# Grouped convolution on 32x32 parts of the TensorE array, with its input regrouped by DMA

## The chip, the cores and the metric

The program runs on all 8 cores of one Trainium2 chip (trn2). Each core does an eighth of the batch and writes its own part of the output; the cores exchange nothing. The metric is the device time in microseconds of the slowest core.

## The reference, cut to what matters

The kernel is one transformer-like block on x of shape 64 x 32 x 512 (batch, channel, feature), in f32:

```python
x = x + attention(dynamic_channel_mix(x, cond), Wq, Wc, Wk, Wv, Wo)
x = x + ffn(conv(x, cond), W, b, A, Bm, Wr)

def conv(x, c):      # 32 channels in, 32 out, 4 groups of 8, 9 taps along the 512 features
    out = lax.conv_general_dilated(x, weight, window_strides=(1,), padding=[(4, 4)],
                                   dimension_numbers=('NCH', 'OIH', 'NCH'), feature_group_count=4)
    return out + (c @ c_weight.T)[:, :, None] + bias[None, :, None]

def ffn(x):          # 512 -> 512, and 4 experts of rank 8 mixed by a softmax gate
    gates = softmax(x @ Wr.T)
    return x @ W.T + b + sum_e(2 * gates_e * (x @ A_e.T) @ Bm_e.T)
```

The change touches the convolution only. Its input is x1, the sum after the attention; its output feeds the feed-forward part.

## The kernel before, in words

A core has 8 of the 64 batches. They are worked in two halves, t = 0 and t = 1, of NB = 4 batches each; 4 batches by C = 32 channels fill the P = 128 partitions. The 512 features are held by phase: feature 4m + p stands at column p * 128 + m, so there are NP = 4 phases of M = 128 columns, and a convolution of 9 taps becomes sums over 3 shifts d of m and over phases p (in) and q (out).

There is no planner. Each engine's block is a hand-written list of calls in a fixed order, and every hand-over is a semaphore; an engine does its list strictly in order. Around the change the list of TensorE is: `attention_out_low(0)`, `attention_out_high(1)`, `attention_out_rest(1)`, `turn_phases(0)`, `attention_out_low(1)`, `convolve(0, first two batches)`, `turn_phases(1)`, the rest of `convolve(0)`, `convolve(1)`, and then the feed-forward matmuls. The names that matter:

- `attention_out_high`, `_rest`, `_low` (L461, L467, L472): 4 matmuls each of 128x512 that make the attention's output in the PSUM bank `ps_x(t)`, out of split weights and activations (high part, low part). `attention_low(t)` (DVE, L710) makes the low part that the last of the three needs.
- `first_residual(t)` (DVE, L716): x1 = `ps_x` + x. The tile x1 is called `k_rot` in the profile, since the two share memory, and `out_sb` is called `q_rot`.
- `lay_bias(t)` (DVE, L727) writes the convolution's bias into the same PSUM bank, onto which the convolution adds.
- `turn_phases(t)` (TensorE, L482): 16 matmuls of 32x32 with 128 columns, which move x1 from (batch, channel) rows to (phase, channel) rows in four PSUM banks. `phase_rows(t)` copies them to SBUF as `x1_ph` (`x_ph` in the profile): two batches on ACT (L895), two on DVE (L722).
- `convolve(t, batches)` (TensorE, L495): for each batch and shift d one matmul of the full 128x128 array with 128 columns, `x1_ph` against the weights `wconv` (128 x 384, most of it zeros, since each channel meets 8 of the 32). That is 12 for a half. Every f32 matmul stands in the profile as two records, as do its weight loads, so 24 matmuls are x48.
- `conv_high(t)` (ACT, L899) and `conv_low(t)` (DVE, L732) split the result into two parts, `conv_hi` and `conv_lo`, for the feed-forward matmuls.
- `feed_forward_first/rest/low(t, n)` (L505, L511, L516): 4 matmuls each, with 292 columns for n = 0 (outputs 0 to 255, 4 gate columns and 32 LoRA columns) and 256 columns for n = 1. First needs `conv_hi`, rest needs `conv_hi` and `wf_lo`, low needs `conv_lo`.
- The gate: once `feed_forward_low(t, 0)` is done, DVE and ACT work in turn through `gate_max` (L737), `gate_exp` (L908), `gate` (L741 to L746), `low_high` (L903) and `low_rest` (L752). Then TensorE turns the result in `lora_turn(t)` (L524), `low_copy` (ACT, L913) takes it to SBUF, and `lora(t, n)` (L532) adds it to the outputs. DVE's list has `conv_low(0)`, `conv_low(1)`, `gate_max(0)`, `gate(0)`, `low_rest(0)`, then the same three of t = 1.
- `second_residual` (DVE, L765) makes the output and two queues store it (L268 and L917).
- `keep_clock(acc, n)` (L276): n bf16 matmuls of 128x512 on constants, into a bank that is overwritten later. Before the change it is used in the first 10 us only.
- SP issues `val_blk<-val` (L264), eight transfers inside SBUF from 32 partitions, of 68 KB each in 128 runs of 544 bytes; the profile shows them at 18 to 30 us.
- ACT splits the feed-forward weights (`wf_hi`, L937) and POOL makes their low part (`wf_lo`, L1015) in the same stretch.

Of the kernel before, what the change touches and what calls it, by code (L numbers as in the profile page):

```python
# [10 lines left out]
P = 128  # L11
# [15 lines left out]
TAPS = 9  # L27
E, R = 4, 8
# [11 lines left out]
LATE = {"wconv": 3 * P}  # L40
FH = F // 2
OUTER = {"half_0": FH, "gates": GW, "half_1": FH}

BATCHES_ACT, BATCHES_DVE = slice(0, 2), slice(2, NB)
# [10 lines left out]
def build(nc, first, condition, mixing, x_tok, latent_w, wq, tables, wo, late, wf, wlora, out):  # L56
# [10 lines left out]
    with ctx:  # L67

# [72 lines left out]
        wo_raw = sb("wo_raw", [P, NC, F])  # L141
        conv_hi, conv_lo = sb("conv_hi", [P, T, NP, P], f32r), sb("conv_lo", [P, T, NP, P], f32r)
# [35 lines left out]
        def conv_columns(t): return ps_y(t).rearrange("m (b q o) -> m b q o", b=NB, q=NP)  # L178
        def in_batches(a, t): return a[:, t, :, :].rearrange("m q (b o) -> m b q o", o=C)
# [11 lines left out]
        def ps_logit(t): return ps_logits(t)[:, 0:KMIX]  # L191
# [36 lines left out]
        att_hi_ready, att_lo_ready, rows_dve, rows_act, conv_hi_ready, conv_lo_ready = (  # L228
            sem("att_hi_ready"), sem("att_lo_ready"), sem("rows_dve"), sem("rows_act"), sem("conv_hi_ready"),
            sem("conv_lo_ready"))  # L230
        low_hi_ready, low_lo_ready = sem("low_hi_ready"), sem("low_lo_ready")
        phases_mm, bias_laid = sem("phases_mm"), sem("bias_laid")
# [6 lines left out]

        def by_phase_from(batches): return ps[:, 2 * batches.start:2 * batches.start + 2, 0:M]  # L240
        def by_phase_to(t, batches): return x1_ph[:, t, batches, 1:M + 1]

        @block.sync
        def _(sp):
# [27 lines left out]
        def _(pe):  # L272
# [202 lines left out]
            def turn_phases(t):  # L475

                pe.wait_ge(x1_ready, t + 1)
                pe.wait_ge(att_lo_ready, T)
                for b in range(NB):
                    tok = slice(C * b, C * b + C)  # L480
                    for p in range(NP):
                        mm = pe.matmul(bank(b // 2, b % 2)[C * p:C * p + C, 0:M], table("ident")[tok, tok],  # L482
                                       x1[tok, t, p * M:(p + 1) * M], start=True, stop=True)
                mm.then_inc(phases_mm, 1)

            def convolve(t, batches):
# [3 lines left out]
                pe.wait_ge(rows_dve, t + 1)  # L490
                pe.wait_ge(rows_act, t + 1)
                pe.wait_ge(bias_laid, t + 1)
                for b in batches:
                    for d in range(3):
                        mm = pe.matmul(ps_y(t)[:, b * P:(b + 1) * P], x1_ph[:, t, b, d:d + M], wconv[:, d, :],  # L495
                                       start=False, stop=(d == 2), skip_group_check=True)
                if batches[-1] == NB - 1:
                    mm.then_inc(y_mm, 1)
# [91 lines left out]
            feed_forward_first(0, 1)  # L590
# [13 lines left out]
        def _(dve):  # L604
# [113 lines left out]
            def phase_rows(t):  # L718
                dve.wait_ge(phases_mm, t + 1)
                if t == 0:  # L720
                    dve.wait_ge(edges_cleared, 1)
                dve.tensor_copy(by_phase_to(t, BATCHES_DVE), by_phase_from(BATCHES_DVE)).then_inc(rows_dve, 1)  # L722

            def lay_bias(t):

                dve.wait_ge(x1_ready, t + 1)
                dve.tensor_copy(ps_y(t).rearrange("m (b q o) -> m b q o", b=NB, q=NP),  # L727
                                conv_bias[:, NB * t:NB * t + NB, :].unsqueeze(2).to_broadcast([P, NB, NP, C])).then_inc(bias_laid, 1)

            def conv_low(t):  # L730
                dve.wait_ge(conv_hi_ready, t + 1)
                dve.tensor_tensor(in_batches(conv_lo, t), conv_columns(t), in_batches(conv_hi, t).bitcast(f32), ALU.subtract)\  # L732
                   .then_inc(conv_lo_ready, 1)
# [97 lines left out]
        def _(act):  # L831
# [59 lines left out]
            def phase_rows(t):  # L891
                act.wait_ge(phases_mm, t + 1)
                if t == 0:
                    act.wait_ge(edges_cleared, 1)
                act.activation(by_phase_to(t, BATCHES_ACT), by_phase_from(BATCHES_ACT), ACT.Copy).then_inc(rows_act, 1)  # L895

            def conv_high(t):
                act.wait_ge(y_mm, t + 1)
                act.activation(in_batches(conv_hi, t), conv_columns(t), ACT.Copy).then_inc(conv_hi_ready, 1)  # L899
# [249 lines left out]
```

## Time and profile before

| what | value |
|---|---|
| median of the two runs shown | 59.57 us (57.73 and 61.4) |
| time of the profiled execution | 58.13 us |
| its span, slowest core (core 5) | 56.3 us |
| spans of the eight cores | 55.4 to 56.3 us |
| granted TensorE clock, every core | 1.00 |
| TensorE matmul busy in that span | 51.7 us (92%) |

The span runs from a core's first instruction to its last; the time of the execution is 1.8 us longer. Times below are microseconds from the start of the span of core 5.

### The profile page before, as it was taken

Reading aid. Unit: us, or ns where it says so; the run is one execution under the profiler, and the core shown is the slowest. Engines: PE = TensorE matmul, PEld = TensorE weight load, DVE = VectorE, ACT = ScalarE, POOL = GpSimd, SP = SyncE. Lnnn points to the kernel's source line nnn. Section 1 sums busy time; section 2 is a strip of 40 time slices with the busy share of each in tenths; the row PEclk is TensorE's granted clock in tenths of the full one; section 3 lists DMA queues with packets and bytes.
Section 4 is the critical chain, followed back from the end, with each engine's and each line's share of the span. In section 5 each row is a group of like instructions: output and inputs, shape, how many; then the busy total and the mean of one; then the engine's idle time right before and its main releaser. Section 6 shows DMA issues by size and latency. Waiting matters only on the chain.

```text
span 56.3 us, 1544 instructions; the slowest of 8 cores (55.4 to 56.3 us)
## 1 busy us (share of the span) xinstructions
PE 51.7 (92%) x640; PEld 39.9 (71%) x640; DVE 31.3 (56%) x72; ACT 30.3 (54%) x68; POOL 25.8 (46%) x27
## 2 busy tenths in 40 slices
PE   4969999999999999999989999999999999999910
PEld 2317583999747785687666777786798999999900
DVE  2000239589599694199999342676396323447530
ACT  1801681144798999999988970194602404243100
POOL 6905104999659999579660017039950000000000
PEclk9999999999999999999999999999999999999999
DMA  0695899999999977400350000000000000000342
GB/s 0 145 137 145 235 386 408 218 257 283 331 296 338 340 241 123 104 18 12 90 113 12 0 0 0 0 0 12 0 0 0 0 12 0 0 0 0 105 173 95
DMA packets 3431, 6.52 MB, mean 116 GB/s; under 512 B 382, under 2 KB 2430, under 8 KB 3168
## 3 DMA queue, kind: packets, MB, share of 16 engines
q1 hardware_dynamic: 2992, 6.09, 38.7%
q10 hardware_dynamic: 432, 0.33, 1.8%
q8 instruction: 5, 0.08, 0.5%
q14 instruction: 2, 0.02, 0.1%
HBM read 5.34 MB, written 0.52 MB: 104 GB/s over the span
## 4 chain that ended last, share of the span: by engine, by line
PE 80%; ACT 7%; DMA 6%; DVE 1%; issue 1%; ACTq 0%
PE ps L495 10%; DMA first_sb<-in_first 6%; PE ps L472 4%; PE ps L461 4%; PE ps L505 4%; PE ps L511 4%; PE ps L467 4%; PE ps L516 4%; PE ps L328 4%; PE ps L433 3%; PE ps L309 3%; PE ps L334 3%; PE ps L407 3%; PE ps L446 2%; PE ps L276 2%; PE ps L294 2%
## 5 line engine op out<-in xcount | busy, mean ns | idle before, releaser
L1015 POOL TENSOR_TENSOR wf_lo<-wf_raw,wf_hi 128x548 fp32r<-128x548 f32 x4 | 5.4, 1367 | 7.2 <-ACT wf_hi L937 7.2
L1019 POOL TENSOR_TENSOR wo_lo<-wo_raw,wo_hi 128x512 fp32r<-128x512 f32 x4 | 5.1, 1283 | 1.5 <-ACT wo_hi L941 1.5
L495 PEld LDWEIGHTS ps<-late_sb,x_ph 128*128 128x128 f32 x48 | 5.6, 192 | 0.3 <-issue 0.2
L495 PE MATMUL ps<-late_sb,x_ph 128*128 128x128 f32 x48 | 5.8, 277 | 0.0
L1040 POOL TENSOR_TENSOR wq_lo<-wq_sb,wq_hi 128x512 fp32r<-128x512 f32 x4 | 5.0, 1288 | 1.1 <-ACT wq_hi L937 1.1
L276 PE MATMUL ps<-const-bfloat16-1.0 128*128 128x512 bf16 (+1 forms) x10 | 4.6, 606 | 0.8 <-PEq L1141 0.8
L865 ACT ACTIVATE k_blk<-ps,mixing_sb 128x512 f32<-128x512 f32 x8 | 4.9, 724 | 0.0
L1035 POOL MEMSET val_blk<- 128x4352 f32 x1 | 3.7, 3720 | 0.0
L607 DVE COPY mid_rows<-mid 128x256 f32<-128x256 f32 x1 | 0.3, 294 | 5.3 <-ACT mid L928 5.3
L276 PEld LDWEIGHTS ps<-const-bfloat16-1.0 128*128 128x128 bf16 x10 | 1.3, 140 | 2.5 <-issue 2.4
L732 DVE TENSOR_TENSOR conv_lo<-ps,conv_hi 128x512 fp32r<-128x512 f32 x2 | 1.4, 692 | 2.9 <-ACT conv_hi L899 2.9
L433 PE MATMUL ps<-tables_sb,prob 128*128 128x128 f32 x16 | 2.6, 287 | 0.3 <-ACT prob L880 0.3
L899 ACT ACTIVATE conv_hi<-ps 128x512 fp32r<-128x512 f32 x2 | 1.2, 598 | 3.1 <-PE ps L495 3.1
L511 PE MATMUL ps<-wf_lo,conv_hi 128*128 128x292 f32 (+1 forms) x16 | 2.9, 300 | 0.0
L694 DVE TENSOR_TENSOR prob<-ps,s_max 128x512 f32<-128x512 f32 x4 | 2.8, 691 | 0.1
L446 PE MATMUL ps<-val_blk,prob_t 128*32 128x68 f32 x128 | 2.7, 224 | 0.1
L672 DVE TENSOR_TENSOR q_rot<-ps,latent_sb 128x512 f32<-128x512 f32 x2 | 1.4, 690 | 2.5 <-PE ps L363 2.0
L505 PE MATMUL ps<-wf_hi,conv_hi 128*128 128x292 f32 (+1 forms) x16 | 2.8, 296 | 0.0
L889 ACT ACTIVATE att_hi<-ps 128x512 fp32r<-128x512 f32 x2 | 1.2, 598 | 2.9 <-PE ps L453 2.9
L446 PEld LDWEIGHTS ps<-val_blk,prob_t 128*32 128x32 f32 x128 | 2.0, 108 | 0.9 <-issue 0.5
L690 DVE TENSOR_REDUCE s_max<-ps 128x16 f32<-128x512 f32 x4 | 2.7, 679 | 0.0
L516 PE MATMUL ps<-wf_hi,conv_lo 128*128 128x292 f32 (+1 forms) x16 | 2.7, 289 | 0.0
(135 smaller groups left out, 128.9 us busy)
## 6 DMA issues: line engine op xcount, KB each, us to landing
wf_raw<-in_wf SPq DMA_DIRECT2D x1, 1096.0 KB, 17.5
wq_sb<-in_wq SPq DMA_DIRECT2D x2, 512.0 KB, 9.7
wo_raw<-in_wo SPq DMA_DIRECT2D x1, 1024.0 KB, 14.4
val_blk<-val SPq DMA_DIRECT2D x8, 68.0 KB, 2.8
latent_sb<-in_latent_w SPq DMA_DIRECT2D x1, 528.0 KB, 7.7
x_in<-in_x_tok SPq DMA_DIRECT2D x1, 512.0 KB, 6.6
tables_sb<-in_tables SPq DMA_DIRECT2D x1, 320.0 KB, 11.1
out<-q_rot SPq DMA_DIRECT2D x2, 128.0 KB, 1.8
```

Source lines behind the costliest of these rows:

```text
L276: pe.matmul(acc[:, 0:width], busy[:, 0:P], busy[:, 0:width], start=True, stop=True)
L433: mm = pe.transpose(ps_prob(t, half)[:, c * P:(c + 1) * P], prob[:, t, slots, :].rearrange("p h k -> p (h k)"), table("ident"))
L446: mm = pe.matmul(ps_att(t, half)[tok, c * HH * DV:(c + 1) * HH * DV], prob_t[:, t, half, c, tok], val_blk[:, t, b, :, quad * DV:(quad + 1) ...
L495: mm = pe.matmul(ps_y(t)[:, b * P:(b + 1) * P], x1_ph[:, t, b, d:d + M], wconv[:, d, :], start=False, stop=(d == 2), skip_group_check=True)
L505: pe.matmul(ps_outer(t, n), conv_hi[:, t, q, :], wf_hi[:, q, outer_columns(n)], start=(q == 0), stop=False)
L511: pe.matmul(ps_outer(t, n), conv_hi[:, t, q, :], wf_lo[:, q, outer_columns(n)], start=False, stop=False)
L516: mm = pe.matmul(ps_outer(t, n), conv_lo[:, t, q, :], wf_hi[:, q, outer_columns(n)], start=False, stop=(n == 0 and q == NP - 1))
L865: act.activation(k_blk[:, t, e, :, :].rearrange("p c n -> p (c n)"), ps_tk(t), ACT.Copy, scale=mixing_part("quarter")[:, e:e + 1]).then_in ...
L1015: pool.tensor_tensor(lo[:, n, :], raw[:, n, :], hi[:, n, :].bitcast(f32), ALU.subtract).then_inc(lo_ready, 1)
L1019: pool.tensor_tensor(wo_lo[:, c, :], wo_raw[:, c, :], wo_hi[:, c, :].bitcast(f32), ALU.subtract)\
L1035: pool.memset(val_blk[:, :, :, :, :], 0.0).then_inc(blocks_cleared, 1)
L1040: pool.tensor_tensor(wq_lo[:, q, :], wq_sb[:, q, :], wq_hi[:, q, :].bitcast(f32), ALU.subtract).then_inc(wq_lo_ready, 1)
```

## The change

`turn_phases` and `phase_rows` go. x1 is regrouped by DMA instead: for each half four transfers inside SBUF, one for each batch, of 32 rows of 2,048 bytes each into 128 partitions of 512 bytes (64 KB). SP issues those of batches 0 and 2, ACT those of 1 and 3, each after a wait for x1. The rows of `x1_ph` are then in the order (channel, phase), so a group of 8 channels with its 4 phases is 32 neighbouring rows.

`convolve(t)` works by groups: for each pair of batches, shift d, group g and batch b one matmul of 32x32 with 128 columns, 48 for a half, with the result as rows (batch, phase and channel of the group) in four PSUM banks, one for each group. ACT and DVE copy two banks each to SBUF (`conv_rows`, in the memory of `hid`, free by then), and `turn_conv(t)` turns the four 128x128 blocks onto the laid bias. Bias, `conv_high` and `conv_low` take the new column order (phase, batch, channel), which is contiguous. The weights `wconv` shrink from 128 x 384 to 128 x 96.

In the lists: TensorE does `convolve(0)`, two fillers, `turn_conv(0)`, two fillers, `feed_forward_first(0, 0)`, `convolve(1)`, the rest of (0, 0), `turn_conv(1)`, `feed_forward_first(0, 1)`, and then the (1, 0) matmuls. DVE does `first_residual(0)` ahead of `attention_low(1)`. On ACT the issues of half 0 stand between the third and the fourth `wf_hi`, and those of half 1 ahead of `conv_rows_copy(0)`.

```diff
-LATE = {"wconv": 3 * P}
+LATE = {"wconv": 3 * NP * GROUP}
...
+        conv_rows = hid
...
+        def ps_y_group(t, g): return ps_y(t).rearrange("m (q b g o) -> m g b q o", q=NP, b=NB, g=GROUPS)[:, g, :, :, :]
+        PAIRS = (slice(1, 3), slice(5, 7))
+        def ps_conv(g): return ps[:, PAIRS[g // 2].start + g % 2, 0:M]
+        def ps_conv_pair(n): return ps[:, PAIRS[n], 0:M]
...
+        def x1_of(t, b): return x1[C * b:C * b + C, t, :].rearrange("c (p m) -> c p m", p=NP)
+        def x1_ph_of(t, b): return x1_ph[:, t, b, 1:M + 1]
...
+            for t in range(T):
+                sp.wait_ge(x1_ready, t + 1)
+                if t == 0:
+                    sp.wait_ge(edges_cleared, 1)
+                for b in range(0, NB, 2):
+                    sp.dma_start(x1_ph_of(t, b), x1_of(t, b)).then_inc(x_regrouped[t][b], 16)
...
-            def turn_phases(t):
...
+            def convolve(t):
...
+                else:
+                    pe.wait_ge(rows_act, t)
+                    pe.wait_ge(rows_dve, t)
+                for first in range(0, NB, 2):
+                    batches = range(first, first + 2)
+                    for b in batches:
+                        pe.wait_ge(x_regrouped[t][b], 16)
+                    for d in range(3):
+                        for g in range(GROUPS):
+                            rows = slice(C * g, C * g + C)
+                            for b in batches:
+                                mm = pe.matmul(ps_conv(g)[C * b:C * b + C, :], wconv[rows, d, :], x1_ph[rows, t, b, d:d + M],
+                                               start=(d == 0), stop=(d == 2))
+                mm.then_inc(c_mm, 1)
+
+            def turn_conv(t):
+
                 pe.wait_ge(bias_laid, t + 1)
...
+                for n, copied in enumerate((rows_act, rows_dve)):
+                    pe.wait_ge(copied, t + 1)
+                    for g in range(GROUPS // 2 * n, GROUPS // 2 * (n + 1)):
+                        mm = pe.matmul(ps_y_group(t, g), conv_rows[:, t, g, :],
+                                       table("ident").rearrange("p (b q o) -> p b q o", b=NB, q=NP),
+                                       start=False, stop=(g == GROUPS - 1), is_transpose=True, skip_group_check=True)
+                mm.then_inc(y_mm, 1)
...
-            turn_phases(0)
             attention_out_low(1)
-            convolve(0, range(0, 2))
-            turn_phases(1)
-            convolve(0, range(2, NB))
-            convolve(1, range(NB))
+            convolve(0)
+            keep_clock(bank(0, A), 2)
+            turn_conv(0)
+            keep_clock(bank(0, A), 2)
             feed_forward_first(0, 0)
+            convolve(1)
             feed_forward_rest(0, 0)
             feed_forward_low(0, 0)
+            turn_conv(1)
+            feed_forward_first(0, 1)
             feed_forward_first(1, 0)
             feed_forward_rest(1, 0)
             feed_forward_low(1, 0)
-            feed_forward_first(0, 1)
             lora_turn(0)
...
             attention_low(0)
+            first_residual(0)
             attention_low(1)
-            first_residual(0)
             lay_bias(0)
-            phase_rows(0)
             first_residual(1)
             lay_bias(1)
-            phase_rows(1)
+            conv_rows_copy(0)
+            conv_low(0)
             lora_rest()
-            conv_low(0)
+            conv_rows_copy(1)
             conv_low(1)
...
+            def regroup(t):
+                act.wait_ge(x1_ready, t + 1)
...
+                for b in range(1, NB, 2):
+                    act.dma_start(x1_ph_of(t, b), x1_of(t, b)).then_inc(x_regrouped[t][b], 16)
...
-            weight_high(wf_raw, wf_hi, wf_hi_ready, range(1, NP))
-            phase_rows(0)
+            weight_high(wf_raw, wf_hi, wf_hi_ready, range(1, 3))
+            regroup(0)
+            weight_high(wf_raw, wf_hi, wf_hi_ready, range(3, NP))
             act.wait_ge(wlora_in, 16)
             act.activation(wlora_sb[:, :], wlora_raw[:, :], ACT.Copy).then_inc(wlora_hi_ready, 1)
-            phase_rows(1)
+            regroup(1)
+            conv_rows_copy(0)
             conv_high(0)
+            conv_rows_copy(1)
             conv_high(1)
```

## Rows read from the trace of the kernel before

**Rows 1.** The page: its first line and the busy time of each engine.
```profile
span 56.3 us, 1544 instructions; the slowest of 8 cores (55.4 to 56.3 us)
PE 51.7 (92%) x640; PEld 39.9 (71%) x640; DVE 31.3 (56%) x72; ACT 30.3 (54%) x68; POOL 25.8 (46%) x27
```

**Rows 2.** The chain that ended last: start us, us, what; from 36 us on.
```profile
36.33 1.07 PE ps L472 x4
...
38.33 0.91 PE ps L467 x4
39.24 0.43 PE ps L482 x32
39.67 1.13 PE ps L472 x4
40.80 1.34 PE ps L495 x12
...
42.57 4.21 PE ps L495 x36
46.78 0.54 PE ps L505 x4
...
50.51 0.11 PE ps L524
...
53.77 0.42 DVE q_rot L765
```

**Rows 3.** Timeline, ACT and DVE (start us, us, engine, line; idle before in brackets).
```profile
36.86 1.75 ACT L937 ACTIVATE wf_hi<-wf_raw 128x548 fp32r<-128x548 f32 x3
...
40.84 0.69 DVE L716 TENSOR_TENSOR k_rot<-ps,x_in 128x512 f32<-128x512 f32 x1 [0.55 <-PE ps L472]
...
42.75 0.38 ACT L895 ACTIVATE x_ph<-ps 128x256 f32<-128x256 f32 x1 [1.99 <-PE ps L482]
```

**Rows 4.** Timeline: four 128x128 turns and the ACT copy behind them.
```profile
35.73 0.60 PE L453 MATMUL ps<-tables_sb,att 128*128 128x128 f32 x4
...
36.37 0.60 ACT L889 ACTIVATE att_hi<-ps 128x512 fp32r<-128x512 f32 x1 [2.91 <-PE ps L453]
```

**Rows 5.** Timeline, DVE: the second conv_low and the gate of half 0.
```profile
47.45 0.69 DVE L732 TENSOR_TENSOR conv_lo<-ps,conv_hi 128x512 fp32r<-128x512 f32 x1 [1.99 <-ACT conv_hi L899]
...
48.43 0.16 DVE L737 TENSOR_REDUCE g_max<-ps 128x1 f32<-128x4 f32 x1 [0.29 <-PE ps L516]
...
49.99 0.19 DVE L752 TENSOR_TENSOR low_parts<-low,low_parts 128x32 fp32r<-128x32 f32 x1 [0.32 <-ACT low_parts L903]
```

**Rows 6.** Matmuls on parts of the array: timeline pieces; one L422, ns min/median/max.
```profile
26.35 1.15 PE L422 MATMUL ps<-k_blk,q_t 64*32 64x128 f32 x64
...
39.17 0.50 PE L482 MATMUL ps<-k_rot,tables_sb 32*32 32x128 f32 x32
...
L422 PE MATMUL ps<-k_blk,q_t x128: 266/269/294, 23.7 to 27.2; 64*32 64x128 f32 x128
```

**Rows 7.** DMA: issue ns min/median/max, landing, of core 5, core 6; a stretch; stores.
```profile
L264 SPq DMA_DIRECT2D val_blk<-val x4: 585/587/588, 26.0 to 27.9; - x4
...
DMA to landing us min/median/max: 2.1/2.1/2.4
...
L264 SPq DMA_DIRECT2D val_blk<-val x4: 586/713/1682, 25.0 to 27.2; - x4
...
DMA to landing us min/median/max: 2.3/3.1/4.5
...
27.00:30.00 3.00, 2.62 (x92) 1.84 (x77) 2.93 (x5) 2.74 (x6) 1.53 (x2) 1.00 0.42 96
...
L917 ACTq DMA_DIRECT2D out<-q_rot x2: 338/346/353, 52.5 to 54.2; - x2
...
DMA to landing us min/median/max: 1.7/1.8/1.8
```

**Rows 8.** Timeline: three fillers early in the span.
```profile
8.66 1.49 PE L276 MATMUL ps<-const-bfloat16-1.0 128*128 128x512 bf16 x3
```

More of the change, by code:

```diff
@@ L27 @@
 TAPS = 9
+GROUP = 8
+GROUPS = C // GROUP
 E, R = 4, 8
@@ L227, in build @@
             sem("o_mm"), sem("att_ready"), sem("att_turned"), sem("x_mm"), sem("x1_ready"))
-        att_hi_ready, att_lo_ready, rows_dve, rows_act, conv_hi_ready, conv_lo_ready = (
-            sem("att_hi_ready"), sem("att_lo_ready"), sem("rows_dve"), sem("rows_act"), sem("conv_hi_ready"),
-            sem("conv_lo_ready"))
+        att_hi_ready, att_lo_ready, conv_hi_ready, conv_lo_ready = (
+            sem("att_hi_ready"), sem("att_lo_ready"), sem("conv_hi_ready"), sem("conv_lo_ready"))
+        x_regrouped = [[sem(f"x_regrouped_{t}_{b}") for b in range(NB)] for t in range(T)]
+        c_mm, rows_act, rows_dve = sem("c_mm"), sem("rows_act"), sem("rows_dve")
         low_hi_ready, low_lo_ready = sem("low_hi_ready"), sem("low_lo_ready")
-        phases_mm, bias_laid = sem("phases_mm"), sem("bias_laid")
+        bias_laid = sem("bias_laid")
         y_mm, g_mm, z_mm = sem("y_mm"), sem("g_mm"), sem("z_mm")
@@ L473, in attention_out_low @@
                 mm.then_inc(x_mm, 1)
-            def turn_phases(t):
[L477 to L486, printed above, removed]
+            def convolve(t):
                 if t == 0:
@@ L489, in convolve @@
                     pe.wait_ge(edges_cleared, 1)
-                pe.wait_ge(rows_dve, t + 1)
-                pe.wait_ge(rows_act, t + 1)
-                pe.wait_ge(bias_laid, t + 1)
[L493 to L498, printed above, removed]
+                else:
[13 more added lines that the diff above has]
+            def turn_conv(t):
+                pe.wait_ge(bias_laid, t + 1)
+                for n, copied in enumerate((rows_act, rows_dve)):
[5 more added lines that the diff above has]
+                mm.then_inc(y_mm, 1)
             def feed_forward_first(t, n):
@@ L889, in attention_high, with conv_rows_copy @@
                 act.activation(att_hi[:, t, :, :].rearrange("p c n -> p (c n)"), ps_turned(t), ACT.Copy).then_inc(att_hi_ready, 1)
-            def phase_rows(t):
-                act.wait_ge(phases_mm, t + 1)
+            def regroup(t):
+                act.wait_ge(x1_ready, t + 1)
                 if t == 0:
                     act.wait_ge(edges_cleared, 1)
-                act.activation(by_phase_to(t, BATCHES_ACT), by_phase_from(BATCHES_ACT), ACT.Copy).then_inc(rows_act, 1)
+                for b in range(1, NB, 2):
+                    act.dma_start(x1_ph_of(t, b), x1_of(t, b)).then_inc(x_regrouped[t][b], 16)
+            def conv_rows_copy(t):
+                act.wait_ge(c_mm, t + 1)
+                act.activation(conv_rows[:, t, 0:GROUPS // 2, :], ps_conv_pair(0), ACT.Copy).then_inc(rows_act, 1)
             def conv_high(t):
                 act.wait_ge(y_mm, t + 1)
-                act.activation(in_batches(conv_hi, t), conv_columns(t), ACT.Copy).then_inc(conv_hi_ready, 1)
+                act.activation(whole(conv_hi, t), ps_y(t), ACT.Copy).then_inc(conv_hi_ready, 1)
             def low_high(t):
@@ L1065, in conv_blocks @@
 def conv_blocks(w):
-    group = w.shape[1]
-    out = np.zeros((NP, C, 3, NP, C), np.float32)
+    out = np.zeros((GROUPS, GROUP, NP, 3, NP, GROUP), np.float32)
     for p in range(NP):
@@ L1073, in conv_blocks @@
                 if 0 <= tap < TAPS:
-                    for o in range(C):
-                        first = o // group * group
-                        out[p, first:first + group, d, q, o] = w[o, :, tap]
-    return out.reshape(P, 3 * P)
+                    out[:, :, p, d, q, :] = w[:, :, tap].reshape(GROUPS, GROUP, GROUP).swapaxes(1, 2)
+    return out.reshape(P, 3 * NP * GROUP)
 def constants():
```

22 lines of the change are left out of this document (8 added, 14 removed).

## The prediction

> **What bounds the kernel now.** I first read the page for the busy times [rows 1]: TensorE works 51.7 of 56.3 us, no other engine over 56%. Then I read the chain that ended last [rows 2], since a share does not say what ends a stage. From 39.24 to 53.77 it is TensorE alone, with no wait in it; the last piece is a DVE addition of 0.42 and behind it a store. So up to here a microsecond taken from TensorE's list is a microsecond gained, as long as nobody else becomes late. In that chain the parts that the change replaces are two turns of 0.43 (one is shown) and 12 + 36 records of the convolution, 1.34 + 4.21 = 5.55 us, 0.116 each: 6.4 us in all. The feed-forward part begins at 46.78. The timeline [rows 5] then tells who would be late next: DVE waits 1.99 for conv_high before the second conv_low, and starts the gate of half 0 only behind that, 0.29 after it; the gate runs from 48.43 to 49.99 + 0.19 = 50.18, and TensorE meets it at 50.51 [rows 2]. That is 0.33 us of slack, the number to keep.
>
> **The new convolution.** A half has 48 matmuls, 96 records, each of 128 columns. One shift of one batch pair uses 4 row groups by 2 column groups, so 8 parts of the array. The nearest rows are L422, also 8 parts and 128 columns: 64 records in 1.15 us, less the 0.27 that one takes, is 0.88, or 0.0137 a record [rows 6]. L482 uses all 16 parts: 32 in 0.50, less the same 0.27, is 0.23, or 0.007. I take 8 parts, because the list names only two batches at a time: 96 x 0.0137 = 1.31 us of streaming per half, 0.66 per batch pair, and 0.27 more until the last result is there. The other bound is 0.67 per half. Going over to small parts and back costs TensorE time too: L482 holds the chain for 0.43 where its streaming is 0.23, and the four matmuls of L472 behind it take 1.13 where the four of the same width ahead of it, L467, take 0.91, 0.23 each [rows 2]. I count 0.4 for the round trip.
>
> **The transfers.** `val_blk` is the nearest row [rows 7]: also 32 partitions, 128 runs of 544 bytes. Its issue holds the queue for 0.59 (the next one starts 0.63 later) and it lands 2.1 after the issue starts; on core 6 the median is 3.1 and the worst 4.5. The lower bounds are the stores: 0.35 for the issue and 1.8 for the landing. Two queues issuing at once inside SBUF are not in the trace. The engines' share was 0.42 over 3 us in which four such transfers went through, 1.26 us, or 0.31 for each. I take 0.59 and 2.1, with 0.15 for the second pair.
>
> The Trainium skill ("DMA: Bandwidth & Descriptors", section "Issuing engines are not separate DMA queues") says that transfers issued by several engines run on the same 16 DMA engines and interleave, so a second queue saves only issue time. By it the four data phases stand in line behind each other: the first starts at 38.16 + 2.1 - 0.31 = 39.95 on the clock below and the last ends at 41.21 instead of 41.05, and the sum would be 58.8 instead of 58.6. No run here shows the two queues together yet.
>
> **Half 0, step by step.** The last of the attention's output matmuls for t = 0 end at 36.33 + 1.07 = 37.40 [rows 2]. DVE now does the residual first: it starts 0.04 later, as at 40.84 behind the end of L472 at 40.80 [rows 2, 3], takes 0.69, and x1(0) is there at 38.14. DVE's `attention_low(1)` follows, 38.14 to 38.8, and is hidden: TensorE wants it at 39.24, the end of the work ahead of it. ACT has two `wf_hi` of 0.58 (three take 1.75) by 38.03 [rows 3] and then waits for x1, so both queues issue at 38.16. Batches 0 and 1 land at 40.26, batches 2 and 3 at 38.16 + 0.63 + 2.1 + 0.15 = 41.05. TensorE is free at 40.1, since the turn of 0.43 and the way back of 0.2 are gone from between the two attention parts; it waits some 0.2 and then 0.1 for the second pair: 40.3 to 40.96, 41.05 to 41.71, last result 41.98.
>
> The wf_hi, the POOL work on it and the LoRA weights behind the two issues on ACT get 1.2 us later, the last wf_hi to 40.0; rest(0, 0) wants them at 46 us, so they stay hidden, and would cost only from a delay of several us. Not hidden is `regroup(1)`. x1(1) is ready at 40.21 + 0.69 = 40.9 (now 41.53), and ACT holds its two issues until 40.92 + 2 x 0.63 = 42.18; `conv_rows_copy(0)` stands behind them. Its copy is 0.38 [rows 3], to 42.57; DVE's copy of the same size starts at 42.0 and is done by then. With issues of 0.35 it would be 0.2 earlier. `turn_conv(0)` is four full turns: L453 to its copy is 0.64 [rows 4]. 42.62 + 0.64 = 43.26; conv_high 0.60 and 0.04, so `feed_forward_first(0, 0)` starts at 43.90 against 46.78 now. The four fillers, 0.23 each, fall in waits of 0.6 and 0.6 and cost nothing; without such a wait they would cost 0.9.
>
> **Half 1, and the sum.** first(0, 0) 0.54 [rows 2], convolve(1) 1.31 + 0.4 (its transfers landed by 43.8), rest and low of (0, 0) 1.08: 47.2. Its turn gives the result at 47.82, conv_high ends at 48.46, conv_low (0.69, rows 5) at 49.15. Only then may DVE start gate 0, although its matmuls were done at 47.3. The gate takes 50.18 - 48.43 = 1.75 [rows 5]: 50.90, and TensorE can go on with `lora_turn(0)` at 50.98. TensorE itself is there earlier: turn 47.64, first(0, 1) 48.1, a wait of 0.4 for conv_high(1), and the three of (1, 0) to 50.15. So it stands 0.8 us. Behind `lora_turn(0)` the list is as before: 53.77 - 50.51 = 3.26 [rows 2], during which gate 1 (1.74 after gate 0) comes 0.2 before it is wanted. The last DVE addition starts at 54.24 against 53.77.
>
> That is 0.47 us later, although TensorE does 6.4 - 2 x 1.31 - 2 x 0.44 - 0.4 = 2.5 us less. The gain goes into three waits: for the transfers, for the gate, and for the hand-over through copies and turn in front of each half. The sum stands against the profiled execution: 58.13 + 0.47 = 58.6. The median shown, 59.57, is of 57.73 and 61.4; I reckon from the profiled one, which lies near the lower.
>
> **The rivals.**
> (a) Small matmuls and issues come at their lower bounds. Each half streams in 0.67, issues are 0.35. For it: 16 parts reach 0.007 [rows 6]. Against: eight different parts at a time. Half 0 then waits for the second pair until 40.7, its result is there at 41.3, ACT's copy at 42.1, first(0, 0) starts at 43.4; half 1 is 0.64 shorter, its result comes at 46.7, 1.1 earlier than in the forecast, and so does the end: 57.5 us. Even this is 1.1% under 58.13; over 2% needs transfers faster than any row here as well.
> (b) The transfers land late (the slower side). All eight cores now wait for eight transfers each, and the slowest counts. Core 6's median of 3.1 in place of 2.25 adds 0.9 to all that follows, its worst of 4.5 adds 2.2: 59.5 to 60.8, say 60.2. It becomes over 2% slower once the second pair lands 0.7 us later than at 41.05. Against: core 5's four spread over 0.3 only.
> (c) TensorE's clock falls to 1.2 GHz in the waits of half 0. Early in the span three fillers take 1.49, 0.50 each [rows 8], where matmuls of the same 512 columns later take 0.23 [rows 2]; the granted share reads 1.00 throughout, so only durations tell. TensorE had started idle and waited much there. Half speed over the 3.6 us of streaming from convolve(0) to convolve(1) is 61 to 62 us. Against: L422 and L482 are small matmuls too, with waits of a few tenths beside them, and the 512 columns behind them keep 0.23; and the fillers stand in the two longest waits.
> (d) The change doesn't do what it says: parts of one column do not run beside each other, as four row groups write the same partitions. Then 96 records x 0.116 / 2 are 5.6 us a half in place of 1.31, 67 us. L482 does just that over four banks and overlaps [rows 6]; hardly possible.
>
> **How the numbers follow.** Forecast 0.52, with 58.0 to 59.2; (a) 0.16; (b) 0.24; (c) 0.06; (d) 0.02. 2% of 58.13 is 1.16, about what a measurement of this kernel can tell from no change: the lines are 56.97 and 59.29. Faster: half of (a), 0.08, since hand-overs may also be shorter than counted, and 0.01 of the forecast, 0.09. Slower: most of (b), 0.22, (c), (d), and 0.03 of the forecast, 0.33. Within: 0.58. The range leaves out the worst of (b) and all of (c) and (d) above and reaches past (a) below: 57.3 to 60.3.
>
> **What would show it.** Right: L482 gone; the new convolution at 0.013 to 0.015 us a record; landings of 2.1 to 2.4; `feed_forward_first(0, 0)` at about 43.9; ACT still issuing when convolve(0) is done; DVE's conv_low(1) directly ahead of the first g_max; TensorE idle some 0.8 us before `lora_turn(0)`, with DVE as the releaser, and 0.4 before first(1, 0). Wrong: first(0, 0) after 44.6 (transfers) or before 43.4 (packing); 512-column matmuls at 0.43; no wait at `lora_turn(0)`, which would put the end on TensorE's own list and the time near 57.5.

## The result, and the profile after

| | median us (lowest to highest), runs |
|---|---|
| before | 57.88 (57.46 to 62.08), 10 |
| after | 61.44 (59.37 to 61.88), 11 |
| ratio after / before, with its 95% interval | 1.0293 [1.0241, 1.0346] |

The change makes the kernel slower by 2.9%, 1.7 us of 57.88. I had forecast 58.6 us and "within 2%". The ratio compares runs of both kernels whose cores showed the full clock or nearly; in most runs of after some cores showed about 0.87, so its median lies higher than the ratio says.

The profiled execution of after took 58.8 us and looks like the forecast. That is chance: half 0's attention output was complete at 36.63 there, against 37.40 on the slowest core of before, and up to that point the two kernels do the same work. I therefore count from the end of the last `attention_out_low(0)` matmul, called A below, to the end of the last DVE addition. In before this is 16.79 to 16.82 us on all eight cores; in after it is 17.96 to 17.98 on cores 1, 3, 5, 7 and 18.38 to 18.39 on cores 0, 2, 4, 6. The even cores decide, with +1.6 us, and this agrees with the timed 1.7. (In both kernels x1(0) comes between: 0.73 behind A in after, 0.90 in before.)

The page of after, its first line and busy times, which answer to [rows 1]:
```profile
span 56.7 us, 1736 instructions; the slowest of 8 cores (56.1 to 56.8 us)
PE 48.8 (86%) x731; PEld 36.5 (64%) x732; DVE 31.1 (55%) x72; ACT 30.2 (53%) x68; POOL 25.9 (46%) x27
```
TensorE has 2.9 us less to do and the end still comes later. Where these went is in the chain that ended last, here of core 1, whose columns are those of [rows 2]:
```profile
36.66 0.70 DVE k_rot L731
...
37.38 2.54 DMA x_ph<-k_rot
...
40.05 1.58 PE ps L499 x94
41.63 0.54 PE ps L285 x2
...
42.21 0.64 PE ps L509 x4
...
42.87 0.61 ACT conv_hi L917
...
43.52 0.80 PE ps L519 x4
44.33 1.52 PE ps L499 x93
45.85 0.73 PE ps L525 x4
46.58 0.54 PE ps L530 x4
47.12 0.45 PE ps L509 x4
...
47.60 0.61 ACT conv_hi L917
...
48.23 0.69 DVE conv_lo L746
48.92 0.08 DVE g_max L750
...
50.39 0.20 DVE low_parts L765
...
50.72 0.29 PE ps L538
...
54.17 0.42 DVE q_rot L778
```
From 39.24 on the old chain was TensorE alone. The new one leaves it three times: for the transfers, for ACT's `conv_high(0)` at 42.87, and from 47.60 to 50.72 for ACT and DVE, through the split of half 1 and the whole gate. A fourth wait, for the copies of the result in front of the turn at 42.21, is filled by the fillers (L285). The 5.55 us of full-array convolution are now 1.58 and 1.52.

The timeline of the same core shows the waits themselves, in brackets (columns as in [rows 3]):
```profile
40.05 1.58 PE L499 MATMUL ps<-x_ph,late_sb 32*32 32x128 f32 x96 [0.70 <-DMA x_ph<-k_rot]
...
41.68 0.38 ACT L913 ACTIVATE hid<-ps 128x256 f32<-128x256 f32 x1 [1.66 <-PE ps L499]
...
43.52 0.80 PE L519 MATMUL ps<-wf_hi,conv_hi 128*128 128x292 f32 x4 [0.25 <-ACT conv_hi L917]
...
50.72 0.29 PE L538 MATMUL ps<-tables_sb,low_parts 128*96 128x128 f32 x1 [0.60 <-DVE low_parts L765]
```
And an even core, core 0, where the same 96 records take longer and their result comes later still, with A at 36.13:
```profile
36.16 0.69 DVE L731 TENSOR_TENSOR k_rot<-ps,x_in 128x512 f32<-128x512 f32 x1 [1.28 <-PE ps L481]
...
39.62 1.72 PE L499 MATMUL ps<-x_ph,late_sb 32*32 32x128 f32 x96 [0.77 <-DMA x_ph<-k_rot]
...
41.61 0.38 ACT L913 ACTIVATE hid<-ps 128x256 f32<-128x256 f32 x1 [1.95 <-PE ps L499]
```
From the start of the convolution to ACT's copy it is 1.99 us here against 1.63 on core 1: 0.14 more up to the end of the last record (39.62 + 1.72 = 41.34), and 0.27 from there to the copy where core 1 has 0.05.

The transfers of core 1, SP's and then ACT's, answer to [rows 7]: issue times in ns, and the landing.
```profile
L273 SPq DMA_DIRECT2D x_ph<-k_rot x4: 544/589/607, 37.4 to 40.7; - x4
...
DMA to landing us min/median/max: 2.1/2.2/2.2
...
L909 ACTq DMA_DIRECT2D x_ph<-k_rot x4: 587/690/741, 37.4 to 40.7; - x4
...
DMA to landing us min/median/max: 2.5/2.5/2.6
```

### The profile page after: what moved, and what is told of

It reads as the page before. It is cut to its first block, busy times and chain, and to the rows that moved or that the text cites. A ratio compares the mean times of both kernels' runs of the same rounds, so it can differ in the third digit from the quotient of the medians.

```text
span 56.7 us, 1736 instructions; the slowest of 8 cores (56.1 to 56.8 us)
## 1 busy us (share of the span) xinstructions
PE 48.8 (86%) x731; PEld 36.5 (64%) x732; DVE 31.1 (55%) x72; ACT 30.2 (53%) x68; POOL 25.9 (46%) x27
## 4 chain that ended last, share of the span: by engine, by line
PE 67%; ACT 12%; DVE 8%; DMA 5%; issue 3%; ACTq 0%; DVEq 0%
PE ps L499 6%; PE ps L285 5%; DMA x_ph<-k_rot 5%; PE ps L318 4%; PE ps L337 4%; PE ps L442 3%; PE ps L343 3%; PE ps L525 3%; PE ps L416 3%; PE ps L530 3%; PE ps L455 2%; PE ps L519 2%; ACT conv_hi L917 2%; ACT prob_t L897 2%; PE ps L470 2%
## 5 line engine op out<-in xcount | busy, mean ns | idle before, releaser
L285 PE MATMUL ps<-const-bfloat16-1.0 128*128 128x512 bf16 (+1 forms) x13 | 4.8, 486 | 0.9 <-PEq L1159 0.8
L499 PE MATMUL ps<-x_ph,late_sb 32*32 32x128 f32 x192 | 3.3, 272 | 0.8 <-DMA x_ph<-k_rot 0.8
L499 PEld LDWEIGHTS ps<-x_ph,late_sb 32*32 32x32 f32 x192 | 2.7, 103 | 1.4 <-issue 1.3
L955 ACT ACTIVATE wf_hi<-wf_raw 128x548 fp32r<-128x548 f32 x4 | 2.5, 655 | 1.7 <-issue 1.7
L519 PE MATMUL ps<-wf_hi,conv_hi 128*128 128x292 f32 (+1 forms) x16 | 3.0, 307 | 0.5 <-ACT conv_hi L917 0.5
L318 PE MATMUL ps<-mix_blk,x_in 128*128 128x128 f32 x16 | 2.4, 280 | 1.0 <-DVE mix_blk L654 1.0
L913 ACT ACTIVATE hid<-ps 128x256 f32<-128x256 f32 x2 | 0.8, 383 | 4.4 <-PE ps L499 4.4
L519 PEld LDWEIGHTS ps<-wf_hi,conv_hi 128*128 128x128 f32 x16 | 2.2, 189 | 1.2 <-ACT conv_hi L917 1.2
L525 PE MATMUL ps<-wf_lo,conv_hi 128*128 128x292 f32 (+1 forms) x16 | 3.0, 307 | 0.0
L318 PEld LDWEIGHTS ps<-mix_blk,x_in 128*128 128x128 f32 x16 | 2.0, 192 | 1.4 <-DVE mix_blk L654 1.4
L285 PEld LDWEIGHTS ps<-const-bfloat16-1.0 128*128 128x128 bf16 x14 | 1.4, 114 | 2.3 <-issue 2.0
```

The source lines that it names most:

```text
L285: pe.matmul(acc[:, 0:width], busy[:, 0:P], busy[:, 0:width], start=True, stop=True)
L318: mm = pe.matmul(ps_hid(t)[:, q * P:(q + 1) * P], x_in[:, t, q * M:(q + 1) * M], mix_blk[:, t, :, :].rearrange("r b o -> r (b o)"), start= ...
L499: mm = pe.matmul(ps_conv(g)[C * b:C * b + C, :], wconv[rows, d, :], x1_ph[rows, t, b, d:d + M], start=(d == 0), stop=(d == 2))
L519: pe.matmul(ps_outer(t, n), conv_hi[:, t, q, :], wf_hi[:, q, outer_columns(n)], start=(q == 0), stop=False)
L525: pe.matmul(ps_outer(t, n), conv_hi[:, t, q, :], wf_lo[:, q, outer_columns(n)], start=False, stop=False)
```

## The experiments

Ten further kernels were run, one of them twice. All times below are from A. "End" is the end of the last addition, odd / even cores where they differ, and "ratio" the timed ratio to the kernel before.

| kernel | first feed-forward matmul | end | end against before | ratio [95%] |
|---|---|---|---|---|
| before | 9.11 to 9.15 | 16.80 | | 1 |
| after | 6.90 / 7.33 | 17.97 / 18.39 | +1.17 / +1.59 | 1.0293 [1.0241, 1.0346] |
| regroup_only, first run | 8.43 | 16.09 | -0.71 | 0.9874 [0.9788, 0.9961] |
| the same, regroup_more | 8.42 | 16.09 | -0.71 | 0.9813 [0.9793, 0.9833] |
| gate_first | 6.90 / 7.32 | 17.53 / 17.95 | +0.73 / +1.15 | 1.0196 [1.008, 1.0311] |
| conv_early_plain | 7.70 / 8.06 | 17.04 / 17.42 | +0.24 / +0.62 | 1.0133 [1.0047, 1.0219] |
| conv_early | 7.67 / 8.10 | 16.60 / 17.01 | -0.20 / +0.21 | 1.0166 [1.0091, 1.024] |
| no_wait | 6.15 | 17.21 | +0.41 | 1.0116 [1.008, 1.0152] |
| one_queue | 7.80 | 18.86 | +2.06 | 1.0379 [1.0293, 1.0466] |
| wide | 7.45 | 18.40 (core 4: 19.54) | +1.60 | 1.0379 [1.028, 1.0478] |
| no_fill | 6.91 / 7.33 | 17.98 / 18.39 (core 6: 19.82) | +1.18 / +1.59 | 1.0356 [1.0278, 1.0433] |
| narrow | 6.65 / 6.89 | 17.38 / 17.61 | +0.58 / +0.81 | one run |
| hybrid | 7.63 | 16.05 | -0.75 | 0.9875 [0.9856, 0.9894] |

"End" leaves out what lies behind the last addition, the last store above all. From there to the end of the span it is 2.1 to 2.3 us on every core of before, after, hybrid and both runs of regroup_only, so these compare well by their ends. In other profiles single cores took longer: 2.65 on core 6 of conv_early, 4.47 on core 4 of gate_first, 4.42 on core 2 of no_fill, 4.26 on core 4 of narrow, 4.04 on core 4 of wide, and each of these cores has the longest span of its eight. The cause was not looked for. So a timed ratio can hold more than the end shows, and where the two differ below, this is one place where the difference can lie.

**Regroup by DMA, nothing else** (regroup_only). The full-array convolution stays, with its weights' rows in the new order; `turn_phases` and `phase_rows` go:

```diff
-            turn_phases(0)
             attention_out_low(1)
-            convolve(0, range(0, 2))
-            turn_phases(1)
-            convolve(0, range(2, NB))
+            convolve(0, range(NB))
             convolve(1, range(NB))
```

DVE's `first_residual(0)` stands ahead of `attention_low(1)` here too, and ACT's issues stand between its `wf_hi` as in after.

> The kernel before with the regrouping by DMA alone: the transfers on two queues in place of turn_phases and phase_rows, the weights' rows reordered to fit, the convolution still on the full array (24 matmuls, 5.55 us), no copies, no turns behind it, the feed-forward order of before. Theory A: x1(0) to the first convolution is 2.7 us, the convolution runs 5.6 us without a break, so x1(0) to the first feed-forward matmul is 8.3 to 8.4 us where the kernel before has 8.5 (38.29 to 46.78): a profile within 0.3 us of before. Theory C: a timed loss of 0.5 to 1 us against before although the profile shows next to none, since the slowest of eight cores waits for the latest transfer. Theory B: no small parts are left, so all of the loss goes, profile and timed.

It ended 0.71 earlier, outside what my account said (within 0.3). Of this, 0.17 is the earlier x1(0) (0.73 behind A, against 0.90), which comes with DVE's new order. Behind x1(0) I had counted 2.7 to the first matmul and it was 2.34: a matmul of the full array waits for one batch only, and the first batch is on SP's queue. It is the fastest kernel of all, so it was run again with more rounds:

> regroup_only once more, in five rounds: it beat the kernel before by 0.9874 with an interval from 0.9788 to 0.9961, and its last addition ended 15.36 us after x1(0) on all cores, 0.54 less than in the kernel before. If that is the whole of it, 0.54 of 57.9 us is a ratio of 0.991. If the transfers scatter in some executions (theory C), it comes out nearer to 1.

The ratio is 0.9813 [0.9793, 0.9833], a median of 56.63 beside 57.74. That is 1.1 us, and the ends explain 0.71 of it; where the rest lies is not shown. The timed spans of its cores lie between 54.3 and 55.0, those of before between 55.0 and 56.0. Its page, and its chain on the slowest core, 7:
```profile
span 54.8 us, 1416 instructions; the slowest of 8 cores (54.4 to 54.8 us)
...
PE 49.3 (90%) x576; PEld 38.5 (70%) x576; DVE 30.4 (55%) x70; ACT 29.5 (54%) x66; POOL 25.9 (47%) x27
```
```profile
36.63 0.70 DVE k_rot L711
...
37.35 2.18 DMA x_ph<-k_rot
...
39.67 5.60 PE ps L493 x48
45.27 0.54 PE ps L503 x4
...
46.87 0.54 PE ps L503 x4
...
52.25 0.42 DVE q_rot L754
```
The transfers stand in this chain too, but once, and behind them TensorE never waits again: its own backlog of 5.60 us hides the transfers of half 1, the splits and the gate. So the DMA half of the change, with DVE's new order, is a gain, and the small-part convolution, in this order of work, costs 1.17 + 0.71 = 1.88 us and 0.42 more on even cores.

**The gate ahead of the split of half 1** (gate_first):

```diff
             conv_rows_copy(1)
-            conv_low(1)
             gate_max(0)
             gate(0)
+            conv_low(1)
             low_rest(0)
...
-            conv_high(1)
             gate_exp(0)
+            conv_high(1)
```

> The changed kernel with one thing moved: DVE does the gate of half 0 ahead of conv_low(1), and ACT its exponential ahead of conv_high(1). Theory A (the end hangs on a chain of hand-overs that runs x1 - transfers - convolve - copy - turn - conv_high(1) - conv_low(1) - gate 0 - lora_turn(0)): the gate then starts at about 47.2 instead of 48.84 on the clock of the changed kernel's profile, the wait of 0.6 us at lora_turn(0) goes with its start-up, and the time falls by 0.6 to 0.8 us. Theory B (what was lost is lost at TensorE itself, in the changes between small parts and the full array or in its clock): the order on DVE moves it by 0.2 us at most. Theory C (the timed loss is mostly the scatter of the transfers over eight cores, of which the slowest counts): also under 0.2 of the timed difference stems from the gate, but the profile may still gain; the timed gain is then smaller than the profile's.

The end came 0.44 earlier on all cores, less than the 0.6 to 0.8 expected; the chain of core 1 now passes `g_max` directly behind `feed_forward_low(0, 0)`, and the wait at `lora_turn(0)` is gone:
```profile
47.17 0.56 PE ps L530 x4
...
47.75 0.17 DVE g_max L750
...
48.84 0.80 PE ps L519 x4
...
50.71 0.11 PE ps L538
```
TensorE now waits for `conv_high(1)` instead. The gate was on the path, but worth 0.44, no more. The timed ratios of gate_first and after overlap.

**The order of TensorE** (conv_early, with gate_first's edit; conv_early_plain, without it):

```diff
             keep_clock(bank(0, A), 2)
             turn_conv(0)
-            keep_clock(bank(0, A), 2)
-            feed_forward_first(0, 0)
             convolve(1)
+            feed_forward_first(0, 0)
             feed_forward_rest(0, 0)
```

> The changed kernel with gate_first's order on DVE and ACT, and with convolve(1) directly behind turn_conv(0), ahead of feed_forward_first(0, 0), without the second pair of fillers. Theory A: convolve(1) starts 5.4 us after x1(0), when its first pair has landed (5.25), instead of 6.9; conv_high(0) and both copies are hidden behind it and behind the three feed-forward groups of half 0; the last addition ends 15.5 to 15.9 us after x1(0) (17.2 to 17.7 in the changed kernel, 16.8 to 17.2 in gate_first, 15.9 in the kernel before), so a time 1.3 to 1.8 us under the changed kernel's and within 1% of before. If the small parts cost TensorE itself what is lost (theory B), it stays near gate_first.

> conv_early with the changed kernel's own order on DVE and ACT (conv_low(1) ahead of the gate of half 0). It splits the 1.35 us that conv_early gained in the profile over the changed kernel. Gate 0 then starts behind conv_low(1). If the two moves are independent, the last addition ends 0.45 us later than in conv_early, 16.3 to 16.7 us after x1(0).

The end comes 0.93 earlier in both pairs (17.53 to 16.60, 17.97 to 17.04), the gate's order 0.44 in both pairs again. In the chain of conv_early the convolution of half 1 fills the time in which ACT makes `conv_high(0)`, which after spends waiting (42.87 to 43.52):
```profile
42.38 1.53 PE ps L499 x95
43.91 0.74 PE ps L519 x4
...
45.18 0.56 PE ps L530 x4
...
46.32 0.50 ACT conv_hi L916
...
46.86 0.81 PE ps L519 x4
...
52.35 0.42 DVE q_rot L777
```
What is left against regroup_more, 16.60 - 16.09 = 0.51, comes out of the two chains piece by piece:

- The convolution starts 0.38 later, 3.45 from A against 3.07, since a pair needs ACT's transfer too.
- From there to the first feed-forward matmul it is 4.30 (39.61 to 43.91) against 5.60: 1.30 less.
- `feed_forward_first` to `_low` of (0, 0) take 1.84 against 1.61, 0.23 more; the first of them is the 0.74 behind the small matmuls.
- From 45.74 to 46.86 stand the turn of half 1, `feed_forward_first(0, 1)`, whose 0.47 are only moved, and the wait for `conv_high(1)`: 0.65 more.
- The group behind that wait takes 0.81 against 0.54: 0.27 more.
- From there to the last addition the two `lora_turn` and the work beside them give 0.32 more (3.61 from 48.74 to 52.35, against 3.29).

The sum is 0.55, the 0.51 within the rounding of the pieces. Turning half 1 earlier was not tried. On odd cores the end was as expected (15.88 behind x1(0)), but the time was to be within 1% of before and came 1.7% over it. For conv_early the profile's +0.21 is also below its interval (0.5 to 1.4 us), so for this kernel the sum rests on the profile alone; and the timed ratios of the pair overlap and don't show the 0.44.

**Half 0 on the full array, half 1 on small parts** (hybrid):

```diff
-            convolve(0)
-            keep_clock(bank(0, A), 2)
-            turn_conv(0)
-            keep_clock(bank(0, A), 2)
+            convolve_full(0)
+            convolve(1)
             feed_forward_first(0, 0)
-            convolve(1)
+            turn_conv(1)
             feed_forward_rest(0, 0)
             feed_forward_low(0, 0)
-            turn_conv(1)
-            feed_forward_first(0, 1)
```

> Half 0 convolved on the full array straight onto the bias as in regroup_only, half 1 on small parts behind it, with turn_conv(1) after feed_forward_first(0, 0), so that the copies of half 1 are hidden and only one pass over small parts stands in the list. Theory A: the full half takes 2.8 us from 2.3 us after x1(0), the small one 1.32 and 0.4 for the change, first(0, 0) starts at about 7.1 instead of 7.71, the turn costs 0.45, and the last addition ends 15.1 to 15.3 us after x1(0) against 15.36: 0.1 to 0.3 us under regroup_only. If every pass over small parts costs more than its records say (theory B), it ends later than 15.4.

It reaches the feed-forward part 0.79 ahead of regroup_only and ends with it (16.05 and 16.09), not 0.1 to 0.3 ahead as expected. Timed it is 0.36 us slower than regroup_more (56.99 beside 56.63), which the ends don't show. Half 1 still needs its turn, its copies and the wait for its split, the terms of the account above.

**Without the wait for the transfers** (no_wait). The transfers take the kernel's input x in place of x1, early in the span, so the attention's part is left out of the convolution's input; `convolve(t)` still waits for x1:

```diff
-                        pe.wait_ge(x_regrouped[t][b], 16)
+                    pe.wait_ge(x1_ready, t + 1)
+                    pe.wait_ge(x_early, 16 * T * NB)
...
-            regroup(0)
...
-            regroup(1)
```

> The changed kernel without the transfers of x1: the convolution is fed the block's input x, regrouped the same way at about 10 us, in place of x1 (so the attention's part is left out of the convolution's input), and starts when x1 is there. Theory A: in the profile convolve(0) starts when TensorE is free, about 0.8 us earlier than the 40.05 of the changed kernel, ACT has no issues to make, and the end comes 0.8 to 1.0 us earlier. Theory C: the timed gain is larger than that, 1.5 to 2.0 us, because the scatter over the cores goes as well. Theory B: 0.8 to 1.0 in both.

The end comes 0.76 earlier on odd cores and 1.18 on even ones, so that all end together; timed 1.7% better than after. It is still 1.12 behind regroup_only, which has the wait. In the timeline of core 1 the convolution has no wait ahead of it (no brackets):
```profile
39.77 1.59 PE L499 MATMUL ps<-x_ph,late_sb 32*32 32x128 f32 x96
```

**All transfers on SP's queue** (one_queue):

```diff
-                for b in range(0, NB, 2):
+                for b in range(NB):
...
-            regroup(0)
...
-            regroup(1)
```

> The changed kernel with all four transfers of a half issued by SP, one after the other, and none by ACT. In the changed kernel the four land 2.20, 2.57, 2.84 and 3.22 us after x1, on all cores within 0.1. Theory A: issued 0.63 us apart they land about 2.2, 2.8, 3.5 and 4.1 us after x1, convolve(0) ends about 0.8 us later, and so does everything: 0.6 to 0.9 us slower. If the four only share the engines (the data phases set their landing, not the issues), the last lands at 3.2 to 3.5 all the same and the time stays within 0.3 us, as ACT is rid of its issues.

The end comes 0.89 later on odd cores. The four transfers of half 0 land 2.2, 2.84, 3.47 and 4.1 us behind x1(0); in after it is 2.20, 2.57, 2.84 and 3.2, the same within 0.1 on all eight cores. So a transfer waits for its issue, and the second queue is worth its price. The Trainium skill ("DMA: Bandwidth & Descriptors", section "Issuing engines are not separate DMA queues") says that transfers from several engines interleave on the same DMA engines. The trace agrees. On core 1 of after the DMA engines are nearly full while the four transfers of half 0 move their data (share 0.90, second from the end), and on core 1 of one_queue half empty (0.50):
```profile
38.80:40.00 1.20, 0.55 (x3) 0.12 (x1) 0.61 (x1) 1.16 (x2) 1.13 (x2) 1.00 0.90 189
```
```profile
38.60:40.80 2.20, 1.25 (x48) 0.83 (x49) 1.39 (x2) 0.00 (x0) 2.10 (x2) 1.00 0.50 110
```
With two queues the landings follow each other by 0.27 to 0.37, about what a `val_blk` transfer costs the engines in [rows 7] (0.31), and with one queue by 0.63, the time of an issue. So with one queue the issues set the pace, and with two the shared engines do for the most part. ACT's own issue (0.69 in the middle against SP's 0.59) comes on top; how much of the 0.37 between the first two it makes was not separated.

**All four batches at once: 16 parts** (wide), and **half of the columns** (narrow, which leaves columns 64 to 127 of each block out of the convolution and its copies):

```diff
-                for first in range(0, NB, 2):
-                    batches = range(first, first + 2)
+                for first in range(0, NB, NB):
+                    batches = range(first, first + NB)
```
```diff
-                                mm = pe.matmul(ps_conv(g)[C * b:C * b + C, :], wconv[rows, d, :], x1_ph[rows, t, b, d:d + M],
+                                mm = pe.matmul(ps_conv(g)[C * b:C * b + C, 0:M // 2], wconv[rows, d, :], x1_ph[rows, t, b, d:d + M // 2],
```

> The changed kernel with the convolution's matmuls in another order: shift, group, then all four batches (waiting for all four transfers), so 16 parts of the array follow each other instead of 8. If 16 parts overlap as in the turns of the kernel before (0.007 us a record), a half takes about 0.95 us in the chain instead of 1.58, and theory A says 1.2 us less in all. If the overlap is bounded otherwise (by the matmuls' issue, or by the accumulation in one bank), it stays at 0.0137 a record and nothing moves (within 0.2 us). Since both pairs of transfers landed before the first matmul in the profile of the changed kernel, waiting for all four should cost under 0.3 us.

> The changed kernel with each small matmul of the convolution cut from 128 to 64 columns (the upper half of the convolution's columns is left out, and half of each copy). Theory D (the small matmuls are bound by their number, 0.0166 us for a weight load and a matmul once the first three dozen are through, as the starts in the changed kernel's and the wide kernel's profile suggest): the convolution's piece in the chain stays at 1.4 to 1.6 us. Theory E (they are bound by the time a part of the array is taken, 0.107 us for 128 columns): it falls to 0.8 to 0.9 us.

Wide on core 1, then narrow on core 1; each piece ends one matmul (0.27, or 0.22 in narrow) after its last start:
```profile
41.14 1.48 PE L499 MATMUL ps<-x_ph,late_sb 32*32 32x128 f32 x96 [1.31 <-DMA x_ph<-k_rot]
```
```profile
40.24 1.38 PE L499 MATMUL ps<-x_ph,late_sb 32*32 32x64 f32 x96 [0.65 <-DMA x_ph<-k_rot]
...
44.23 1.24 PE L499 MATMUL ps<-x_ph,late_sb 32*32 32x64 f32 x96
```
From first to last start that is 1.21 for 16 parts, 1.02 to 1.16 for half the columns, and 1.31 in after. Twice the parts or half the columns take off 0.1 to 0.3, not a half. In wide the first 32 records do start within 0.25, close to the pace of [rows 6], and the other 64 take 0.96, or 0.015 each. So the number of records, each with its weight load, counts for more here than the columns or the parts, and the packing of rival (a) does not come; what the later records wait for no run here shows. Wide waits 0.6 longer for its transfers and gets 0.1 back.

**Without fillers** (no_fill):

```diff
-            keep_clock(bank(0, A), 2)
             turn_conv(0)
-            keep_clock(bank(0, A), 2)
```

> The changed kernel without its four fillers around turn_conv(0). Theory A: each pair stands in a wait of about 0.6 us, so the chain keeps its length; between 0.1 us slower and 0.2 us faster. 
```profile
42.00:44.00 2.00, 1.07 (x7) 0.86 (x8) 0.60 (x2) 0.70 (x2) 0.00 (x0) 1.00 0.16 39
44.00:46.00 2.00, 2.00 (x84) 1.75 (x90) 0.92 (x2) 0.00 (x0) 0.00 (x0) 0.62 0.04 8
46.00:48.00 2.00, 2.00 (x36) 1.62 (x21) 0.42 (x1) 0.38 (x1) 0.00 (x0) 0.53 0.00 0
```
```profile
44.37 2.46 PE ps L499 x91
46.83 1.24 PE ps L525 x4
```
The two pieces take 2.46 and 1.24 in place of 1.52 and 0.73, and the core ends 1.43 later. TensorE was working 1.07 of the 2 us ahead of the fall. But the same fall stands on core 4 of wide, which has the fillers (0.63 and 0.52 from 42 to 46, after TensorE had worked 1.46 of the 2 us from 40 to 42). The intervals of no_fill and after overlap (1.0356, 1.0293), so whether the fillers keep the clock up in some share of the runs is not settled.

## Why the prediction was wrong

Its picture was right in the main and its sum too small: +0.47 forecast, +1.17 measured on odd cores and +1.6 on the even ones, which decide. By its own steps, on core 1 of after, in us behind x1(0), which the forecast places 0.74 and the trace 0.73 behind A:

| step | predicted | measured | miss so far |
|---|---|---|---|
| first convolution matmul | 2.16 | 2.69 | +0.53 |
| start of first(0, 0) | 5.76 | 6.16 | +0.40 |
| start of rest(0, 0) | 8.01 | 8.49 | +0.48 |
| turn of half 1 | 9.08 | 9.76 | +0.68 |
| gate of half 0 starts | 11.01 | 11.48 | +0.47 |
| `lora_turn(0)` | 12.84 | 13.36 | +0.52 |
| last addition starts | 16.10 | 16.81 | +0.71 |

- **The transfers, the step that failed first.** I took 2.1 to the landing for both queues, from SP's row, as if two transfers at once did not slow each other. SP's did land at 2.20, but ACT's at 2.57, and the first pair needs both; the first matmul follows 0.12 later. That is +0.53. The second pair was there at 3.2 in place of 2.91. The better reckoning stood beside it in the prediction and was not used: four data phases in line, 0.31 each, put the landings at about 2.1, 2.4, 2.75 and 3.07 behind x1(0), against the measured 2.20, 2.57, 2.84 and 3.2. Even there only the last landing went into the sum of 58.8, and not the second, on which the first matmul hangs. Rival (b) had the place right and the mechanism wrong: nothing scattered, every core was late by the same amount.
- **The even cores.** +0.42 in `convolve(0)` is in no term of mine. It shows in every kernel in which the last landing, at 3.2, falls into the small matmuls of the first pair (after, gate_first, no_fill, both conv_early); narrow has 0.23 of it. It is not there (at most 0.08) in wide (last landing ahead of them), one_queue (last landing behind the first pair's work), no_wait (no transfers then) and hybrid (full array in half 0). Its cause stays open.
- **The small matmuls.** 96 records stream in 1.31 to 1.32 us, the 1.31 of the forecast. In part that is luck: the rate was taken from L422 because it too uses 8 parts, but wide with 16 parts takes 1.21, where my other bound was 0.67. The cost of the changes around the small matmuls was mis-sized in its place: I charged 0.4 to convolve(1) and got 1.52 for 1.71, but first(0, 0), behind a wait, took 0.80 where 0.54 was counted, rest(0, 0), behind small matmuls, 0.73, and `lora_turn(0)`, behind a wait, 0.29 for 0.11.
- **The gate.** 1.75 was right, DVE's conv_low(1) stands directly ahead of g_max, and TensorE stood 0.60 at `lora_turn(0)` (0.8 forecast) with DVE as releaser. gate_first confirms the wait and prices its removal at 0.44.
- **ACT's issues.** I expected ACT to be still issuing when convolve(0) was done. It was not: the issues ended at 41.47, the copy of the result begins at 41.68. The late transfers had removed that wait (0.15) and the one for the second pair (0.1), the hand-overs up to first(0, 0) took 0.12 more than counted, and so the miss of 0.53 became 0.40.
- **What I did not see** is how much of the loss is order alone. I listed the three waits but costed them as given. Two moves within the lists give back 0.93 and 0.44.

By size, of the 1.12 missed on the even cores, 0.40 is there at first(0, 0), 0.12 more at `lora_turn(0)`, 0.19 behind it, and 0.42 is theirs alone.

Rival (c)'s clock fall exists, at 1.1 to 1.4 us on one core where I had said 2.4 or more on all, and it is nowhere in after's profile. Rival (d) is excluded by the 1.31. Most of the chance for "slower", 0.22 of 0.33, was put on (b); two misses of 0.4 to 0.5 in steps that I had taken for settled were enough instead.

## What to carry to other kernels

A unit that makes the bounding engine's work shorter also takes away the backlog behind which copies, splits and transfers hide: when the engine's list has no wait in it, price the change by the first wait that appears, and fill that wait from the engine's own list before judging. Split a change of two halves and time each: here regrouping by DMA alone is 1.9% faster and the small-part convolution loses more than that. And where a step needs several transfers that are under way at once, count the DMA engines' time for all of them and take the last landing.

## What the runs showed of the hardware

- 96 f32 records of 32x32, each with its weight load, start within 1.31 us with 128 columns on 8 parts, 1.21 on 16 parts, and 1.02 to 1.16 with half the columns: 0.0106 to 0.0137 each. On 16 parts only the first 32 come close to the 0.007 of [rows 6].
- A group of four full matmuls takes about 0.2 to 0.27 longer in the chain behind a wait (0.80 and 0.81 for L519, 0.54 for the same group in regroup_more's stream) or behind small matmuls (0.73 for L525, against 0.53). Each of the waits measured here costs this besides its idle time.
- Two queues that issue the same transfer at the same moment: SP's lands 2.1 to 2.2 behind its issue, ACT's 2.5 to 2.6, on every core, with the DMA engines at 0.90. The stores of before, issued at different moments, land after 1.8 on either queue.
- Even and odd cores can differ by 0.42 in one stage of the same program.
- The granted clock can fall to 0.52 to 0.63 over some 4 us on a single core, with and without fillers in the gaps, and costs it 1.1 to 1.4 us.
- What follows the last addition can take 4.0 to 4.5 us in place of 2.1 to 2.3 on a single core (core 4 of gate_first, narrow and wide, core 2 of no_fill).
